# Attention scores made by pairs of key tiles, with the low half of the queries on half-array matmuls

## The chip, the cores and the metric

The kernel runs on the 8 cores of one Trainium2 chip, one image on each core; the cores share no data. A core has TensorE (PE: matmuls; its weight loads are listed as PEld), VectorE (DVE), ScalarE (ACT), GpSimd (POOL) and SyncE (SP, which issues most transfers). They run side by side, each in its own program order, and wait for each other by semaphores. Matmuls write to PSUM banks of 128 x 512 fp32 numbers, which ScalarE and VectorE read. The metric is the device time of the slowest core in microseconds.

## The reference: what is computed

For each of 8 images, n = 2048 tokens of 512 channels, and 64 reduced channels:

```python
q = (x @ wq + bq).reshape(b, n, REDUCED)
k = (x @ wk + bk).reshape(b, n, REDUCED)
v = (x @ wv + bv).reshape(b, n, w)
energy = jnp.einsum('bnr,bmr->bnm', q, k)
attn = jax.nn.softmax(energy, axis=-1)
out = jnp.einsum('bnm,bmd->bnd', attn, v).reshape(b, c, h, w)
out = out @ wo + bo
return out + x
```

All of it is fp32.

## The kernel before, in words

**Precision.** TensorE multiplies fp32 numbers in a rounded form (fp32r). So each operand is split into a high part (rounded) and a low part (what is left), and a product is the sum of high x high, high x low and low x high: three matmuls into the same PSUM bank (`product3`, lines 712 to 716, used for the weights, the projections and the values).

**Stages.** The queries of an image are cut into 4 units of 512 (`NU`), the keys into 16 tiles of 128 (`NT`). First wv and wo are multiplied into one 512 x 512 matrix. Phase 1 goes over the 16 key tiles: `make_v(t)` makes the values of a tile (12 matmuls), at t = 1, 4, 7 and 11 (`KQ_AT`) `project_kq` makes the keys and queries of a unit of 512 tokens, and the scores of the first unit are put in between, as the table `SCORES_P1` says. Then each unit u has 16 steps m: in a step the probabilities of key tile m weigh the values into four output banks (`weigh_high`: 8 matmuls, `weigh_low`: 4), and in the first 10 steps the scores of unit u + 1 are made ahead, as the table `SCORES_P2` says. In step 12 `spread_row` brings the row of maxima of the next unit to all partitions.

**Scores before.** Keys and queries have 64 channels, half the array's rows. `k_hl` holds the high keys in rows 0 to 63 and the low keys in rows 64 to 127; `q_hh` holds the high queries twice, `q_ll` the low queries twice. So a matmul of `k_hl` and `q_hh` over 128 rows is high x high plus low x high, and one of `k_hl` and `q_ll` is high x low plus low x low. Each key tile takes these two full matmuls (`scores`, lines 767 and 768) into one of two banks `s_ps`, in turn.

**Around them.** After a projection ScalarE writes the high parts (`kq_high`, line 418, three pieces of 64 x 512), then VectorE the low ones (`kq_low`, line 527, three pieces). PE waits in `k_ready` and `kq_ready` for both counts. ScalarE copies finished scores to SBUF (`keep_scores`, line 433), which frees the bank (semaphore `s_kept`), VectorE takes the running maximum (line 549), later subtracts the maximum of a query (line 584), ScalarE makes the exponential twice (lines 441 and 442, rounded and in full), and VectorE makes the low part (line 591) and the sum over keys (line 605). VectorE finishes a unit's output out of the four output banks (line 639), which frees them for the next unit (`s_o_free`). The order on each engine is the order in which the code is written; there is no scheduler.

Of the kernel before, what the change touches and what calls it, by code (L numbers as in the profile page):

```python
# [28 lines left out]
def attention_block(nc, x, xT, wkq, bkq_dram, wvT, bv, wo, bo, out):  # L29
# [4 lines left out]
    ALU = mybir.AluOpType  # L34
    ACT = mybir.ActivationFunctionType
    AX = mybir.AxisListType
    P = 128

    N, D = x.shape
    R = wkq.shape[1] // 2  # L40
# [30 lines left out]
    FIRST = 0  # L71
# [4 lines left out]
    KQ_AT = {1: 0, 4: 1, 7: 2, 11: 3}  # L76
    SPLIT_AT = {0: 2, 1: 3, 4: 4, 5: 5, 7: 6, 9: 7}
    LATE_QUERY = 5
    SCORES_P1 = [(), (), (0,), (1,), (2, 3), (4,), (5, 6), (7,), (8,), (9,), (10, 11), (12, 13), (14, 15), (), (), ()]
    BIAS_AT = 4  # L80
    BIAS_V = 6
    SPREAD_V = 13


    SCORES_P2 = [(12, 0), (1, 2), (3, 4), (5,), (13, 6), (7,), (14, 8), (9,), (15, 10), (11,),
                 (), (), (), (), (), ()]
    ORDER_P2 = [t for tiles in SCORES_P2 for t in tiles]
    BLOCKS_AT = 9
# [3 lines left out]
    with ExitStack() as ctx:  # L92
# [164 lines left out]
        def read(ap):  # L257

            return ap.bitcast(fp32)

        def unit_cols(u):
            return slice(u * CH, (u + 1) * CH)

        def place(u, t):

            return ring[:, t if t < LATE else t + u % 2 * TPU, :]


        def tiles(u):
            return u * NT  # L270
# [116 lines left out]
        @block.scalar  # L387
        def _(act):

            act.wait_ge(s_wo_in[0], 16)  # L390
            nc.scalar.copy(wvwo_hi[:, 1, :], w_in[:, 1, :]).then_inc(s_wvwo_hi, 1)
            act.wait_ge(s_wv_in[0], 16)
            nc.scalar.copy(wvwo_hi[:, 0, HEAD:D], w_in[:, 0, HEAD:D]).then_inc(s_wvwo_hi, 1)
            for k in range(1, KT):
                act.wait_ge(s_wv_in[k], 16)
                nc.scalar.copy(wvwo_hi[:, 2 * k, :], w_in[:, 2 * k, :]).then_inc(s_wvwo_hi, 1)
                act.wait_ge(s_wo_in[k], 16)
                nc.scalar.copy(wvwo_hi[:, 2 * k + 1, :], w_in[:, 2 * k + 1, :]).then_inc(s_wvwo_hi, 1)
            act.wait_ge(s_wkq_in, 16)
            nc.scalar.copy(wkq_hi[:, :, :], wkq_in).then_inc(s_wkq_hi, 1)  # L400

            def x_high(c, h):

                if c == 0 and h == 0:
                    act.wait_ge(s_xt_head, 16)
                elif h == (c == 0):
                    act.wait_ge(s_xt_in[c % SLOTS], 16 * (c // SLOTS) + 16)
                    if c >= 4:
                        act.wait_ge(s_v_ps, TPU * (c // 2 - 1))
                ks = slice(h * KH, (h + 1) * KH)  # L410
                nc.scalar.copy(chunk_parts(c)[0][:, ks, :], xt_src(c)[:, ks, :]).then_inc(s_xt_hi, 1)

            def kq_high(p):

                s = unit_cols(p)
                act.wait_ge(s_kq_ps, p + 2)
                for dst, src in ((k_hl[0:R, s], 0), (q_hh[R:P, s], R), (q_hh[0:R, s], R)):
                    nc.scalar.activation(dst, kq_ps[p % 2][src:src + R, :], ACT.Identity,
                                         bias=bkq[src:src + R, :]).then_inc(s_kq_hi, 1)

            def v_high(t):
                act.wait_ge(s_v_ps, t + 1)
                nc.scalar.copy(v_hi[:, t, :], o_ps[t % TPU][:, :]).then_inc(s_v_hi, 1)  # L423

            def keep_scores(u, k, t):

                if u > 0 and t < LATE:
                    act.wait_ge(s_less, tiles(u - 1) + t + 1)
                if u == FIRST and t % 2 == 1 and t < 2 * KT:

                    act.wait_ge(s_bias_part, max(1, t - 1))
                act.wait_ge(s_s_ps, tiles(u) + k + 1)
                nc.scalar.copy(place(u, t), s_ps[k % 2][:, :]).then_inc(s_kept, 1)  # L433

            def exps(n):

                if n >= DEPTH and held(n) < 0:
                    act.wait_ge(*used(n - DEPTH))
                act.wait_ge(s_less, n + 1)
                i = n % DEPTH  # L440
                nc.scalar.activation(hi_of(n)[:, :], prob[i][:, :], ACT.Exp).then_inc(s_prob_hi, 1)  # L441
                nc.scalar.activation(prob[i][:, :], prob[i][:, :], ACT.Exp).then_inc(s_prob, 1)  # L442

            for h in range(2):
                x_high(0, h)
            for t in range(KT):
                act.wait_ge(s_w_ps, t + 1)
                nc.scalar.copy(w_hi[:, t, :], o_ps[t][:, :]).then_inc(s_w_hi, 1)
            for h in range(2):
                x_high(1, h)  # L450
            act.wait_ge(s_bkq_in, 16)


            for t in range(NT):
                if t in KQ_AT:
                    kq_high(KQ_AT[t])
                if t == NT - 1:
                    exps(0)
                v_high(t)
                if t == NT - 1:  # L460
                    exps(1)
                for k in SCORES_P1[t]:
                    keep_scores(FIRST, k, k)
                if t in SPLIT_AT:
                    for h in range(2):
                        x_high(SPLIT_AT[t], h)
                if t == BIAS_AT:
                    act.wait_ge(s_bias_part, 2 * KT)
                    nc.scalar.copy(bias_hi[:, :], bias_part[:, :]).then_inc(s_bias_hi, 1)


            for u in range(NU):
                for m in range(NT):
                    ahead = tiles(u) + m + DEPTH - 1

                    if ahead < NU * NT and m > 0:
                        exps(ahead)
                    if u < LAST:
                        for t in SCORES_P2[m]:
                            keep_scores(u + 1, ORDER_P2.index(t), t)  # L480
                    if m == 0:
                        exps(ahead)

        @block.vector
        def _(dve):
# [33 lines left out]
            def kq_low(p, keys=True, queries=True):  # L519

                s = unit_cols(p)
                parts = [(k_hl[R:P, s], k_hl[0:R, s], 0, 1)] if keys else []
                if queries:
                    parts += [(q_ll[R:P, s], q_hh[R:P, s], R, 3), (q_ll[0:R, s], q_hh[R:P, s], R, 3)]
                for dst, hi, r, n in parts:
                    dve.wait_ge(s_kq_hi, 3 * p + n)
                    nc.vector.scalar_tensor_tensor(out=dst, in0=kq_ps[p % 2][r:r + R, :], scalar=bkq[r:r + R, :],
                                                   in1=read(hi), op0=ALU.add,
                                                   op1=ALU.subtract).then_inc(s_kq_lo, 1)

            def v_low(t):

# [178 lines left out]
        def _(pe):  # L711
# [6 lines left out]
            def project_kq(p, cols=slice(0, CH)):  # L718

                pe.wait_ge(s_xt_lo, 4 * p + 4 if cols.stop == CH else 1)  # L720
                if p >= 2:
                    pe.wait_ge(s_kq_hi, 3 * (p - 1))
                    pe.wait_ge(s_kq_lo, 3 * (p - 1))
                if p == 3:
                    pe.wait_ge(s_bias, 1)
                hi, lo = xt_parts(p)
# [6 lines left out]

            def kq_ready(p):

                pe.wait_ge(s_kq_hi, 3 * (p + 1))
                pe.wait_ge(s_kq_lo, 3 * (p + 1))

            def k_ready(t):

                pe.wait_ge(s_kq_hi, 3 * (t // TPU) + 1)
                pe.wait_ge(s_kq_lo, 3 * (t // TPU) + 1)

            def make_v(t, between=None):

# [13 lines left out]
                    if between and k in between:  # L759
                        between[k]()  # L760

            def scores(u, k, t):

                if k >= 2:
                    pe.wait_ge(s_kept, tiles(u) + k - 1)
                s = slice(t * P, (t + 1) * P)
                nc.tensor.matmul(s_ps[k % 2][:, :], k_hl[:, s], q_hh[:, unit_cols(u)], start=True, stop=False)  # L767
                nc.tensor.matmul(s_ps[k % 2][:, :], k_hl[:, s], q_ll[:, unit_cols(u)], start=False,  # L768
                                 stop=True).then_inc(s_s_ps, 1)

            def spread_row(u):

# [56 lines left out]
            for t in range(NT):  # L829
                if t in KQ_AT:  # L830
                    project_kq(KQ_AT[t], slice(XC if t == 1 else 0, CH))
                make_v(t, {0: lambda: spread_row(FIRST)} if t == NT - 1 else None)
                for k in SCORES_P1[t]:
                    if k == 0:
                        kq_ready(0)
                    k_ready(k)
                    scores(FIRST, k, k)
                if t == BIAS_V:

                    kq_ready(1)  # L840
# [14 lines left out]
            for u in range(NU):  # L855
# [4 lines left out]
                for m in range(together):  # L860
                    ahead = SCORES_P2[m] if u < LAST else ()

                    for t in ahead[:-1] if m == 0 else ahead:
                        scores(u + 1, ORDER_P2.index(t), t)
                    if u < LAST and m == ROW_AT:
                        spread_row(u + 1)
                    pe.wait_ge(s_prob_hi, tiles(u) + m + 1)
                    for j in range(TPU):
                        if m == 0:
                            pe.wait_ge(s_o_free, frees(u) - TPU + j + 1)  # L870
                        weigh_high(u, m, j, o_parts(u, j))
                        if m == 0 and j == 0 and ahead:
                            scores(u + 1, ORDER_P2.index(ahead[-1]), ahead[-1])
                    pe.wait_ge(s_prob_lo, tiles(u) + m + 1)
                    for j in range(TPU):
                        mm = weigh_low(u, m, j, o_parts(u, j))
# [45 lines left out]
```

## Time and profile before

| what | value |
|---|---|
| time before, median of 2 runs | 304.63 us (304.46 to 304.8) |
| profiled execution | 305.12 us |
| its span, slowest core (core 2) | 303.3 us |
| spans of all cores | 281.0 to 303.3 us |
| PE busy | 298.0 us (98%), 1265 matmuls |
| PEld busy | 248.6 us (82%) |
| DVE busy | 230.2 us (76%) |
| ACT busy | 141.1 us (47%) |

Times in the profile are microseconds from the start of the span on the slowest core unless a row says ns. A matmul's start is observed and its end is modelled, so the step from one start to the next tells more than the duration; weight loads (PEld) lie beside matmuls. The granted clock is the share of TensorE's full clock that a stretch was granted. L767 is line 767 of the kernel; names such as s_ps<-q_hh,k_hl say what is written and what is read.

### The profile page before, as it was taken

The numbers are of one execution on the slowest core, as the hardware profiler recorded it, in microseconds if no ns is written. First come the engines' busy times: TensorE is split into PE (matmuls) and PEld (weight loads), VectorE is DVE, ScalarE is ACT, GpSimd is POOL, SyncE is SP. The second block draws the span as 40 slices with busy tenths as digits, with TensorE's granted clock in tenths as the row PEclk, the third lists the DMA queues.
The fourth block names the chain that finished last, engine by engine and source line by source line (L and its number), as shares of the span: only waits on it lengthen the run. The fifth ranks groups of instructions, "written<-read, shape, count | busy, mean of one in ns | idle before, by whom it ended". The sixth has DMA issues, their size and how long they took to land.

```text
span 303.3 us, 3637 instructions; the slowest of 8 cores (281.0 to 303.3 us)
## 1 busy us (share of the span) xinstructions
PE 298.0 (98%) x1265; PEld 248.6 (82%) x1265; DVE 230.2 (76%) x405; ACT 141.1 (47%) x251; POOL 15.4 (5%) x20
## 2 busy tenths in 40 slices
PE   8999999999999999999999999999999999999995
PEld 6788888888888888888888888888888887888885
DVE  3577167663669879797997779999988999999912
ACT  3557375545437444433364454436554532566200
POOL 1000831200000000000001000000100000000000
PEclk9988888888888888888888899999999999999999
DMA  7978302960000000000046300005640000200022
GB/s 164 292 271 253 95 0 73 164 113 0 2 0 0 0 0 2 1 0 0 19 176 163 61 2 0 0 0 185 153 80 0 2 0 18 122 2 0 0 71 69
DMA packets 7268, 19.37 MB, mean 64 GB/s; under 512 B 849, under 2 KB 1873, under 8 KB 6354
## 3 DMA queue, kind: packets, MB, share of 16 engines
q1 hardware_dynamic: 5138, 14.95, 15.4%
q0 software_dynamic: 2112, 4.19, 8.1%
q8 instruction: 10, 0.16, 0.2%
q14 instruction: 8, 0.07, 0.1%
HBM read 10.75 MB, written 4.19 MB: 49 GB/s over the span
## 4 chain that ended last, share of the span: by engine, by line
PE 96%; DMA 2%; SPq 1%; ACT 0%; DVE 0%; issue 0%
PE o_ps L780 20%; PE o_ps L786 20%; PE o_ps L781 20%; PE o_ps L716 6%; PE o_ps L715 6%; PE o_ps L714 6%; PE s_ps L767 5%; PE s_ps L768 5%; DMA ring<-in_wo_dram 2%; PE max_ps L716 1%; PE max_ps L715 1%; PE max_ps L714 1%; PE sum_ps L714 1%; PE sum_ps L715 1%; PE sum_ps L716 1%; PE s_ps L786 1%
## 5 line engine op out<-in xcount | busy, mean ns | idle before, releaser
L780 PE MATMUL o_ps<-v_hi,prob_hi 128*128 128x512 f32 (+1 forms) x144 | 58.6, 407 | 0.0
L781 PE MATMUL o_ps<-v_lo,prob_hi 128*128 128x512 f32 (+1 forms) x144 | 58.1, 405 | 0.0
L441 ACT ACTIVATE prob_hi<-prob 128x512 fp32r<-128x512 f32 x36 | 22.8, 633 | 54.5 <-PE o_ps L786 44.9
L786 PE MATMUL o_ps<-v_hi,prob_lo 128*128 128x512 f32 (+1 forms) x144 | 41.4, 405 | 0.0
L549 DVE TENSOR_TENSOR key_max<-ring,key_max 128x512 f32<-128x512 f32 x56 | 38.5, 688 | 2.2
L433 ACT COPY ring<-s_ps 128x512 f32<-128x512 f32 x64 | 35.1, 579 | 5.4 <-PE s_ps L768 5.4
L780 PEld LDWEIGHTS o_ps<-v_hi,prob_hi 128*128 128x128 f32 x144 | 28.9, 201 | 6.8 <-DVE xnat L639 1.0
L781 PEld LDWEIGHTS o_ps<-v_lo,prob_hi 128*128 128x128 f32 x144 | 28.9, 201 | 5.7
L591 DVE TENSOR_TENSOR prob_lo<-prob,prob_hi 128x512 fp32r<-128x512 f32 x36 | 24.7, 687 | 11.6 <-ACT prob L442 11.5
L786 PEld LDWEIGHTS o_ps<-v_hi,prob_lo 128*128 128x128 f32 x144 | 28.6, 201 | 5.6
L780 PE MATMUL o_ps<-v_hi,xt_hi 128*128 128x512 f32 x72 | 29.0, 403 | 0.0
L781 PE MATMUL o_ps<-v_lo,xt_hi 128*128 128x512 f32 x72 | 28.9, 403 | 0.0
L767 PE MATMUL s_ps<-q_hh,k_hl 128*128 128x512 f32 x64 | 26.8, 419 | 0.0
L768 PE MATMUL s_ps<-q_ll,k_hl 128*128 128x512 f32 x64 | 26.8, 419 | 0.0
L442 ACT ACTIVATE prob<-prob 128x512 f32<-128x512 f32 x43 | 26.5, 615 | 0.0
L441 ACT ACTIVATE xt_hi<-xt_in 128x512 fp32r<-128x512 f32 x18 | 11.4, 633 | 31.1 <-PE o_ps L786 23.4
L605 DVE TENSOR_TENSOR key_sum<-key_sum,prob 128x512 f32<-128x512 f32 x37 | 25.3, 685 | 0.0
L534 DVE TENSOR_TENSOR v_lo<-o_ps,v_hi 128x512 fp32r<-128x512 f32 x16 | 11.1, 691 | 16.4 <-ACT v_hi L423 16.2
L423 ACT CAST v_hi<-o_ps 128x512 fp32r<-128x512 f32 x16 | 9.4, 587 | 27.1 <-PE o_ps L716 27.1
L786 PE MATMUL o_ps<-v_hi,xt_lo 128*128 128x512 f32 x72 | 20.6, 404 | 0.0
L639 DVE SCALAR_TENSOR_TENSOR xnat<-o_ps,inv_sum,xnat 128x512 f32<-128x512 f32 (+1 forms) x16 | 11.1, 731 | 8.9 <-PE o_ps L786 8.6
L780 PEld LDWEIGHTS o_ps<-v_hi,xt_hi 128*128 128x128 f32 x72 | 14.4, 200 | 2.9
(214 smaller groups left out, 539.4 us busy)
## 6 DMA issues: line engine op xcount, KB each, us to landing
xnat<-in_x_dram SPq DMA_DIRECT2D x4, 1024.0 KB, 5.9
xnat<-bias_row POOLq DMA_DIRECT2D x4, 1024.0 KB, 8.2
out_dram<-xnat SPq DMA_DIRECT2D x3, 1024.0 KB, 4.0
ring<-in_xT_dram SPq DMA_DIRECT2D x5, 512.0 KB, 5.9
ring<-in_wo_dram SPq DMA_DIRECT2D x4, 256.0 KB, 5.9
xt_in<-in_xT_dram SPq DMA_DIRECT2D x2, 512.0 KB, 4.1
ring<-in_wvT_dram SPq DMA_DIRECT2D x3, 256.0 KB, 5.9
out_dram<-xnat SPq DMA_DIRECT2D x3, 256.0 KB, 3.9
```

Of the source, the lines that this page charges most:

```text
L433: nc.scalar.copy(place(u, t), s_ps[k % 2][:, :]).then_inc(s_kept, 1)
L441: nc.scalar.activation(hi_of(n)[:, :], prob[i][:, :], ACT.Exp).then_inc(s_prob_hi, 1)
L442: nc.scalar.activation(prob[i][:, :], prob[i][:, :], ACT.Exp).then_inc(s_prob, 1)
L549: nc.vector.tensor_tensor(key_max[:, :], place(u, t), before, ALU.max).then_inc(s_key_max, 1)
L591: nc.vector.tensor_tensor(lo_of(n)[:, :], prob[n % DEPTH][:, :], read(hi_of(n)[:, :]), ALU.subtract).then_inc(s_prob_lo, 1)
L605: nc.vector.tensor_tensor(key_sum[:, :], before[:, :], prob[n % DEPTH][:, :], ALU.add).then_inc(s_key_sum, 1)
L714: nc.tensor.matmul(ps, stat_hi, mov_hi, start=first, stop=False)
L767: nc.tensor.matmul(s_ps[k % 2][:, :], k_hl[:, s], q_hh[:, unit_cols(u)], start=True, stop=False)
L768: nc.tensor.matmul(s_ps[k % 2][:, :], k_hl[:, s], q_ll[:, unit_cols(u)], start=False, stop=True).then_inc(s_s_ps, 1)
L780: nc.tensor.matmul(ps[:, cols], hi, v_hi[:, m, cols], start=m == 0, stop=False)
L781: nc.tensor.matmul(ps[:, cols], hi, v_lo[:, m, cols], start=False, stop=False)
L786: mm = nc.tensor.matmul(ps[:, cols], lo, v_hi[:, m, cols], start=False, stop=m == NT - 1)
```

## The change

Two key tiles, an even one and the odd one behind it, are taken as a pair. Each gets one full matmul as before (high x high plus low x high), into its own bank. The second product is now high keys x low queries only: a matmul of 64 rows for the even tile on rows 0 to 63 and one for the odd tile on rows 64 to 127. For that the odd tiles' high keys are also needed in rows 64 to 127 and their low keys move to rows 0 to 63: ScalarE writes the high keys of all tiles into the upper half, then those of odd tiles into the lower half, and VectorE writes the low keys of even tiles below and of odd tiles above, the latter over the high keys that it has read. In all this is four pieces instead of three on ScalarE, and two half pieces instead of one for the low keys on VectorE. The product low x low is dropped. The tables now name pairs, the counts of the waits follow, and in step 0 of a unit the two full matmuls stand ahead of the first output tile and the two halves behind it.

```diff
-    SCORES_P1 = [(), (), (0,), (1,), (2, 3), (4,), (5, 6), (7,), (8,), (9,), (10, 11), (12, 13), (14, 15), (), (), ()]
+    SCORES_P1 = [(), (), (), (0, 1), (2, 3), (4, 5), (6, 7), (), (8, 9), (), (10, 11), (12, 13), (14, 15), (), (), ()]
-    SCORES_P2 = [(12, 0), (1, 2), (3, 4), (5,), (13, 6), (7,), (14, 8), (9,), (15, 10), (11,),
+    SCORES_P2 = [(12, 13), (0, 1), (2, 3), (14, 15), (4, 5), (6, 7), (), (8, 9), (), (10, 11),
...
+        def key_tiles(ap, odd):
+            return ap.rearrange("p (a b i) -> p a b i", b=2, i=P)[:, :, odd, :]
...
-                for dst, src in ((k_hl[0:R, s], 0), (q_hh[R:P, s], R), (q_hh[0:R, s], R)):
-                    nc.scalar.activation(dst, kq_ps[p % 2][src:src + R, :], ACT.Identity,
-                                         bias=bkq[src:src + R, :]).then_inc(s_kq_hi, 1)
+                nc.scalar.activation(k_hl[0:R, s], kq_ps[p % 2][0:R, :], ACT.Identity,
+                                     bias=bkq[0:R, :]).then_inc(s_kq_hi, 1)
+                nc.scalar.activation(key_tiles(k_hl[R:P, s], 1), key_tiles(kq_ps[p % 2][0:R, :], 1), ACT.Identity,
+                                     bias=bkq[0:R, :]).then_inc(s_kq_hi, 1)
+                for dst in (q_hh[R:P, s], q_hh[0:R, s]):
+                    nc.scalar.activation(dst, kq_ps[p % 2][R:P, :], ACT.Identity,
+                                         bias=bkq[R:P, :]).then_inc(s_kq_hi, 1)
...
+                if keys:
+                    dve.wait_ge(s_kq_hi, 4 * p + 2)
+                    for odd, rows in ((0, slice(R, P)), (1, slice(0, R))):
+                        nc.vector.scalar_tensor_tensor(
+                            out=key_tiles(k_hl[rows, s], odd), in0=key_tiles(kq_ps[p % 2][0:R, :], odd),
+                            scalar=bkq[0:R, :], in1=key_tiles(read(k_hl[0:R, s]), odd), op0=ALU.add,
+                            op1=ALU.subtract).then_inc(s_kq_lo, 1)
...
-                pe.wait_ge(s_kq_hi, 3 * (t // TPU) + 1)
-                pe.wait_ge(s_kq_lo, 3 * (t // TPU) + 1)
+                pe.wait_ge(s_kq_hi, 4 * (t // TPU) + 2)
+                pe.wait_ge(s_kq_lo, 4 * (t // TPU) + 2)
...
-            def scores(u, k, t):
-
-                if k >= 2:
-                    pe.wait_ge(s_kept, tiles(u) + k - 1)
-                s = slice(t * P, (t + 1) * P)
-                nc.tensor.matmul(s_ps[k % 2][:, :], k_hl[:, s], q_hh[:, unit_cols(u)], start=True, stop=False)
-                nc.tensor.matmul(s_ps[k % 2][:, :], k_hl[:, s], q_ll[:, unit_cols(u)], start=False,
-                                 stop=True).then_inc(s_s_ps, 1)
+            def scores_full(u, k, t):
+
+                for i in range(2):
+                    if k >= 2:
+                        pe.wait_ge(s_kept, tiles(u) + k + i - 1)
+                    nc.tensor.matmul(s_ps[i][:, :], k_hl[:, (t + i) * P:(t + i + 1) * P], q_hh[:, unit_cols(u)],
+                                     start=True, stop=False)
+
+            def scores_halves(u, k, t):
+
+                for i in range(2):
+                    rows = slice(i * R, (i + 1) * R)
+                    nc.tensor.matmul(s_ps[i][:, :], k_hl[rows, (t + i) * P:(t + i + 1) * P], q_ll[rows, unit_cols(u)],
+                                     start=False, stop=True).then_inc(s_s_ps, 1)
```

How the rows stand on PE at the start of a unit, step 0 (o_ps0 to o_ps3 are the four output banks, s_ps0 and s_ps1 the two score banks). Before:

```order
L767 MATMUL s_ps0<-q_hh,k_hl 128x512
L768 MATMUL s_ps0<-q_ll,k_hl 128x512
L780 MATMUL o_ps0<-v_hi,prob_hi0 128x512 [waits s_o_free,s_prob_hi]
L781 MATMUL o_ps0<-v_lo,prob_hi0 128x512
L767 MATMUL s_ps1<-q_hh,k_hl 128x512
L768 MATMUL s_ps1<-q_ll,k_hl 128x512
L780 MATMUL o_ps1<-v_hi,prob_hi0 128x512 [waits s_o_free]
```

The same place on PE in the changed kernel, where L780 and L787 are the score matmuls and L799 and L800 the weighing:

```order
L780 MATMUL s_ps0<-q_hh,k_hl 128x512
L780 MATMUL s_ps1<-q_hh,k_hl 128x512
L799 MATMUL o_ps0<-v_hi,prob_hi0 128x512 [waits s_o_free,s_prob_hi]
L800 MATMUL o_ps0<-v_lo,prob_hi0 128x512
L787 MATMUL s_ps0<-q_ll,k_hl 128x512
L787 MATMUL s_ps1<-q_ll,k_hl 128x512
L799 MATMUL o_ps1<-v_hi,prob_hi0 128x512 [waits s_o_free]
```

As many matmuls as before, but the two of line 787 use 64 rows each, and they stand next to each other. In the other steps all four of a pair stand together, the two full ones first, each behind its wait for `s_kept`.

On ScalarE and VectorE the change shows behind a projection. VectorE at the last projection, before (line 534 is the low part of the values, line 549 the running maximum):

```order
L534 TENSOR_TENSOR v_lo<-o_ps2,v_hi 128x512 [waits s_v_hi]
L527 SCALAR_TENSOR_TENSOR k_hl<-sum_ps,bkq,k_hl 64x512 [waits s_kq_hi]
L549 TENSOR_TENSOR key_max<-ring,key_max 128x512 [waits s_key_max,s_kept] x2
L534 TENSOR_TENSOR v_lo<-o_ps3,v_hi 128x512 [waits s_v_hi]
L549 TENSOR_TENSOR key_max<-ring,key_max 128x512 [waits s_key_max,s_kept] x2
```

The same place on VectorE in the changed kernel:

```order
L547 TENSOR_TENSOR v_lo<-o_ps2,v_hi 128x512 [waits s_v_hi]
L533 SCALAR_TENSOR_TENSOR k_hl<-sum_ps,bkq,k_hl 64x2x128 [waits s_kq_hi]
L533 SCALAR_TENSOR_TENSOR k_hl<-sum_ps,bkq,k_hl 64x2x128
L562 TENSOR_TENSOR key_max<-ring,key_max 128x512 [waits s_key_max,s_kept] x2
L547 TENSOR_TENSOR v_lo<-o_ps3,v_hi 128x512 [waits s_v_hi]
L562 TENSOR_TENSOR key_max<-ring,key_max 128x512 [waits s_key_max,s_kept] x2
```

One piece of 512 elements has become two of 256, and the first of them waits for ScalarE's second piece instead of its first.

## Rows read from the trace of the kernel before

**Rows 1.** Spans and mean granted clock of all cores, two of them.

```profile
core 0: 281.2 us, clock 0.999
core 2: 303.3 us, clock 0.900
```

**Rows 2.** The page: busy us, share of span, instructions of each engine.

```profile
PE 298.0 (98%) x1265; PEld 248.6 (82%) x1265; DVE 230.2 (76%) x405; ACT 141.1 (47%) x251; POOL 15.4 (5%) x20
```

**Rows 3.** The page: the chain that ended last, by engine.

```profile
PE 96%; DMA 2%; SPq 1%; ACT 0%; DVE 0%; issue 0%
```

**Rows 4.** Waits of PE: us in total, times, longest us.

```profile
PE s_ps L792 <- DVE prob_hi L486: 1.2, 1, 1.2
PE o_ps L810 <- ACT v_hi L398: 0.5, 1, 0.5
PE o_ps L801 <- ACT v_hi L393: 0.2, 1, 0.2
```

**Rows 5.** Windows, line 767 alone: stretch, its length, busy us (count), clock, DMA, GB/s.

```profile
0.00:174.10 174.10, 18.62 (x43) 9.54 (x44) 0.83 0.31 81
174.10:253.00 78.90, 8.20 (x22) 3.81 (x21) 1.00 0.16 41
```

**Rows 6.** Timeline, PE, slow stretch: start us, us, engine, line, what; a pair's scores.

```profile
157.92 0.43 PE L767 MATMUL s_ps<-q_hh,k_hl 128*128 128x512 f32 x1
158.19 0.43 PE L768 MATMUL s_ps<-q_ll,k_hl 128*128 128x512 f32 x1
...
158.97 0.43 PE L780 MATMUL o_ps<-v_hi,prob_hi 128*128 128x512 f32 x1
```

**Rows 7.** Timeline, PE, fast stretch: a pair's scores.

```profile
207.58 0.39 PE L767 MATMUL s_ps<-q_hh,k_hl 128*128 128x512 f32 x1
207.81 0.39 PE L768 MATMUL s_ps<-q_ll,k_hl 128*128 128x512 f32 x1
...
208.49 0.39 PE L780 MATMUL o_ps<-v_hi,prob_hi 128*128 128x512 f32 x1
```

**Rows 8.** Timeline, PEld, last unit: weight loads under matmuls of 256 columns.

```profile
295.85 0.19 PEld L781 LDWEIGHTS o_ps<-v_lo,q_ll 128*128 128x128 f32 x1
295.97 0.19 PEld L786 LDWEIGHTS o_ps<-v_hi,q_ll 128*128 128x128 f32 x1
296.09 0.19 PEld L780 LDWEIGHTS o_ps<-v_hi,w_hi 128*128 128x128 f32 x1
```

**Rows 9.** Timeline, start of the last unit: a weight load behind a stop.

```profile
254.75 0.39 PE L786 MATMUL o_ps<-v_hi,xt_lo 128*128 128x512 f32 x1
254.86 0.19 PEld L780 LDWEIGHTS o_ps<-v_hi,prob_hi 128*128 128x128 f32 x1 [0.15 <-issue]
254.97 0.40 PE L780 MATMUL o_ps<-v_hi,prob_hi 128*128 128x512 f32 x1
```

**Rows 10.** Timeline: the last projection's keys and the first score of tile 12.

```profile
72.53 0.68 ACT L418 ACTIVATE k_hl<-sum_ps,bkq 64x512 fp32r<-64x512 f32 x1 [2.56 <-PE sum_ps L716]
...
73.25 0.74 DVE L527 SCALAR_TENSOR_TENSOR k_hl<-sum_ps,bkq,k_hl 64x512 fp32r<-64x512 f32 x1 [3.61 <-ACT k_hl L418]
...
75.48 0.43 PE L767 MATMUL s_ps<-q_hh,k_hl 128*128 128x512 f32 x1
```

**Rows 11.** Timeline, fast stretch: copies of a pair's scores, and the next pair.

```profile
209.44 1.05 ACT L433 COPY ring<-s_ps 128x512 f32<-128x512 f32 x2
...
211.21 0.39 PE L767 MATMUL s_ps<-q_hh,k_hl 128*128 128x512 f32 x1
```

**Rows 12.** Timeline: VectorE frees the output banks, PE starts the fourth.

```profile
202.98 2.73 DVE L639 SCALAR_TENSOR_TENSOR xnat<-o_ps,inv_sum,xnat 128x512 f32<-128x512 f32 x4
...
206.22 0.39 PE L780 MATMUL o_ps<-v_hi,xt_hi 128*128 128x512 f32 x1
```

**Rows 13.** Timeline: the maxima are ready, and PE spreads their row.

```profile
241.95 0.69 DVE L572 TENSOR_TENSOR wkq_hi<-neg_parts,own 128x512 fp32r<-128x512 f32 x1
...
243.84 0.40 PE L774 MATMUL sum_ps<-wkq_hi,ones_r 128*128 128x512 f32 x1
```

**Rows 14.** Windows: stretch, length, busy PE, PEld, DVE, ACT, POOL, clock, DMA, GB/s.

```profile
203.00:253.00 50.00, 50.00 (x222) 41.37 (x222) 46.32 (x81) 25.46 (x47) 1.28 (x1) 1.00 0.25 64
```

More of the change, by code:

```diff
@@ L521, in kq_low @@
                 s = unit_cols(p)
-                parts = [(k_hl[R:P, s], k_hl[0:R, s], 0, 1)] if keys else []
-                if queries:
[L524 to L529, printed above, removed]
+                if keys:
[5 more added lines that the diff above has]
+                            op1=ALU.subtract).then_inc(s_kq_lo, 1)
+                if queries:
+                    dve.wait_ge(s_kq_hi, 4 * p + 4)
+                    for rows in (slice(R, P), slice(0, R)):
+                        nc.vector.scalar_tensor_tensor(
+                            out=q_ll[rows, s], in0=kq_ps[p % 2][R:P, :], scalar=bkq[R:P, :],
+                            in1=read(q_hh[R:P, s]), op0=ALU.add, op1=ALU.subtract).then_inc(s_kq_lo, 1)
             def v_low(t):
@@ L721, in project_kq @@
                 if p >= 2:
-                    pe.wait_ge(s_kq_hi, 3 * (p - 1))
-                    pe.wait_ge(s_kq_lo, 3 * (p - 1))
+                    pe.wait_ge(s_kq_hi, 4 * (p - 1))
+                    pe.wait_ge(s_kq_lo, 4 * (p - 1))
                 if p == 3:
@@ L734, in kq_ready @@
             def kq_ready(p):
-                pe.wait_ge(s_kq_hi, 3 * (p + 1))
-                pe.wait_ge(s_kq_lo, 3 * (p + 1))
+                pe.wait_ge(s_kq_hi, 4 * (p + 1))
+                pe.wait_ge(s_kq_lo, 4 * (p + 1))
             def k_ready(t):
-                pe.wait_ge(s_kq_hi, 3 * (t // TPU) + 1)
-                pe.wait_ge(s_kq_lo, 3 * (t // TPU) + 1)
+                pe.wait_ge(s_kq_hi, 4 * (t // TPU) + 2)
+                pe.wait_ge(s_kq_lo, 4 * (t // TPU) + 2)
             def make_v(t, between=None):
@@ L832, in _ @@
                 make_v(t, {0: lambda: spread_row(FIRST)} if t == NT - 1 else None)
-                for k in SCORES_P1[t]:
+                for k in SCORES_P1[t][::2]:
                     if k == 0:
@@ L836, in _ @@
                     k_ready(k)
-                    scores(FIRST, k, k)
+                    scores_full(FIRST, k, k)
+                    scores_halves(FIRST, k, k)
                 if t == BIAS_V:
@@ L861, in _ @@
                     ahead = SCORES_P2[m] if u < LAST else ()
-                    for t in ahead[:-1] if m == 0 else ahead:
-                        scores(u + 1, ORDER_P2.index(t), t)
+                    for t in ahead[::2]:
+                        scores_full(u + 1, ORDER_P2.index(t), t)
+                        if m > 0:
+                            scores_halves(u + 1, ORDER_P2.index(t), t)
                     if u < LAST and m == ROW_AT:
@@ L872, in _ @@
                         if m == 0 and j == 0 and ahead:
-                            scores(u + 1, ORDER_P2.index(ahead[-1]), ahead[-1])
+                            scores_halves(u + 1, ORDER_P2.index(ahead[0]), ahead[0])
                     pe.wait_ge(s_prob_lo, tiles(u) + m + 1)
```

## The prediction

> **What bounds the kernel now.** I read the spans of all cores first. The time is that of the slowest core, and that is core 2 with 303.3 us at a mean granted clock of 0.900, where core 0 needs 281.2 us at 0.999 [rows 1]. The program is the same on both, so the 22 us between them are clock, and every price below must be taken on core 2. Next the engines' busy line: PE is busy for 298.0 of 303.3 us, DVE for 76% and ACT for 47% [rows 2]. A busy PE alone proves little, since ends of matmuls are modelled; so I read the chain that ended last, which is 96% PE [rows 3], and the waits of PE, which are three in number, all in the first 10 us, 1.9 us together [rows 4]. From then on PE never stands still: the kernel lasts as long as its matmuls follow each other. A matmul that is really gone shortens the run by its pace (start to start), whatever its modelled duration says.
>
> The pace has two values. Up to 174.1 us the granted clock is 0.81, from there on 1.00 [rows 5]. In the slow stretch the scores of two tiles start at 157.92, 158.19 and so on, and the matmul behind them at 158.97: 1.05 us for four, 0.262 each, while each is modelled as 0.43 long [rows 6]. In the fast stretch the four take from 207.58 to 208.49: 0.227 each, modelled as 0.39 [rows 7]. Of the 64 first matmuls of a tile (one for each key tile and unit), 43 start in the slow stretch and 21 behind it [rows 5] (the one that lies across the border is counted in both windows).
>
> **The change: what goes.** Before, a pair of key tiles takes four matmuls of 128 rows. After, it takes two of 128 rows and two of 64 rows, one on each half of the array, into two PSUM banks. If the two halves run at once, a pair lasts three paces instead of four, so each tile saves half a pace: 43 x 0.131 + 21 x 0.1135 = 5.63 + 2.38 = 8.0 us. If the clock rises at a fixed time and not at a fixed place, all 32 matmuls are saved at the fast pace: 32 x 0.227 = 7.3 us.
>
> No row of before shows a matmul on half the rows, so that the halves overlap is an assumption. The Trainium skill ("TensorE: Matmul & The Clock Gate", Part 3, The mechanism) says that matmuls on different row groups start about 4 ns apart; no run here shows it yet.
>
> **What comes in.** The array goes from whole to halves and back once for each pair, 64 switches in all, 43 at the slow clock and 21 at the fast one. The price of a switch is the unknown on which all hangs. Below, it is nothing: in all of before, the next weight load lies under the running matmul, and two loads fit under one matmul, since with matmuls of 256 columns loads follow each other every 0.12 us [rows 8] and the pace of a 512-column matmul is 0.227. It can't be a gain, as nothing else leaves the program. Above, it is this: the array has to be empty before the other division may begin, and only then are weights loaded. The tail of a matmul beyond its pace is 0.43 - 0.262 = 0.168 us slow and 0.39 - 0.227 = 0.163 fast [rows 6, 7], and a load without cover costs 0.11 (load at 254.86, matmul at 254.97 [rows 9]), 0.12 by [rows 8], thus 0.14 at the slow pace. So a switch costs at most 0.31 slow, 0.28 fast.
>
> I take one weight load for each pair, 0.14 or 0.12, that is 0.07 or 0.06 for a switch. The reason: the halves need two loads between two matmuls where one was needed so far, 0.24 us of loading against 0.227 of matmul, so the second half has no margin [rows 8] and either it or the first full matmul behind it will stick out; while the tail is a modelled number, so the part of the upper end that rests on it is the weaker. Price: 43 x 0.07 + 21 x 0.06 = 4.3 us. Net gain 8.0 - 4.3 = 3.7 us.
>
> The row of the 256-column matmuls shows loads hidden without any waiting [rows 8], but all with the array undivided. The Trainium skill ("TensorEngine Tiling (Array Packing)", Key Properties) says that changing the tiling mode, not just the tile, drains TensorE. By its word the price is at least the tail at each switch; that is the third rival below.
>
> **What is moved and costs nothing.** *Projections.* ScalarE makes one more piece of high keys (64 x 256) ahead of VectorE's low keys, and VectorE writes these in two pieces. The tightest place is the last projection: ScalarE starts at 72.53, VectorE is through at 73.25 + 0.74 = 73.99, and the first score of tile 12 starts at 75.48 [rows 10]. Pieces of 256 elements have no row; at the full price of 512, 0.68 and 0.74, the keys are ready at 75.41, still in time. The cover is the twelve matmuls of a value tile; without it the change would lose up to 1.4 us here. *Waiting for free banks.* The second pair waits for ScalarE's two copies: they start at 209.44, take 1.05 and end at 210.49, and the next pair starts at 211.21 [rows 11]. The 0.72 us of slack shrink by one pace to 0.49. *Start of a unit.* The scores between the first and the second output tile shrink from two matmuls to one pair of halves, so the last output bank is wanted at 205.99 instead of 206.22; VectorE frees it at 202.98 + 2.73 = 205.71 [rows 12]. *Row of maxima.* In step 9 VectorE now takes two tiles instead of one, 0.69 us more, ahead of the maximum; this was ready at 241.95 + 0.69 = 242.64 and used at 243.84 [rows 13], and step 9 itself grows by one pace, so about 0.7 us remain. No DMA is moved.
>
> **Sum.** The profiled execution took 305.12 us, its span 303.3; 305.12 - 3.7 = 301.4. It lies 0.49 above the median of the runs, 304.63; against that the forecast is **300.9 us**.
>
> **Rivals.** (1) *Switches are free.* For it: loads every 0.12 us, hidden in every row [rows 8]. Against: never two under one matmul. Gain 7.3 to 8.0: 296.6 to 297.3 us. (2) *The halves do not overlap.* Nothing in the trace speaks for overlap, since all 1265 matmuls use all rows. Then four paces stay four: 304.6 us. (3) *Each switch drains the array* and the next weights are still loaded in time: 43 x 0.168 + 21 x 0.163 = 10.6 us against 8.0 gained, 307.3 us. (4) *Each switch drains the array and loads only then*: 43 x 0.31 + 21 x 0.28 = 19.2 us against 8.0: 315.8 us, slower. For it: the load behind a stop does cost 0.11 [rows 9]. Against: in the undivided array loads are never held back by a running matmul. Its place is the border between full and half matmuls; it decides from half a pace per switch on, 0.13 us, and makes the kernel slower by 2% from 14.1 / 64 = 0.22 us. (5) *VectorE becomes the bound* where the clock is full: it is busy for 46.3 of 50 us there [rows 14], and 8 paces less make it 46.3 of 48.2. It would keep at most the 2.4 us of the fast part; the forecast would be 303.3 us. Against: the steps without scores are longer for PE than for VectorE.
>
> **Chances.** Two per cent is about what a measurement of this kernel can tell from no change: below 298.5 or above 310.7 us. Forecast (a switch costs 0.03 to 0.11) 0.34; free switches 0.25; no gain, by halves in turn or a price of half a pace or by VectorE, 0.12; drain alone 0.08; drain and load 0.21. So faster by over 2%: 0.25; within: 0.54; slower: 0.21. The range goes from just under the free case, 296.4, to 313.0: the last 3 us to the upper bound need the modelled tail to be real in full at every switch, and with what lies beside them hold about 1 in 10. The likeliest case alone spans 298.5 to 303.6.
>
> **What would show it.** In the changed kernel: the starts of the two half matmuls of a pair (together: they overlap; one pace apart: rival 2; 0.11 to 0.14: the second load sticks out); from the last full matmul to the first half and from the half to the matmul behind it (one pace: free; 0.1 more: load; 0.16 more: drain; 0.28 or more: both); waits of PE behind 10 us (none expected); VectorE's busy time in the fast stretch. I am wrong altogether if cores 2 and 3 are granted another clock than here: up to 22 us hang on that, in the changed kernel as in this one.

## The result, and the profile after

The changed kernel takes 310.27 us (median of 11 runs, 309.48 to 313.95), the kernel before on the same chip 304.81 us (10 runs). The ratio is 1.0181, with a 95% interval from 1.0158 to 1.0205: it got slower by 5.5 us. The forecast was 300.9 us, 3.7 us faster.

First the spans and clocks of all cores of the changed kernel, two of them, then its line of busy us by engine and the chain that ended last.

```profile
core 3: 288.5 us, clock 1.000
core 7: 308.2 us, clock 0.903
```

```profile
PE 302.7 (98%) x1265; PEld 238.1 (77%) x1265; DVE 231.7 (75%) x409; ACT 142.8 (46%) x255; POOL 15.4 (5%) x20
...
PE 96%; DMA 2%; SPq 1%; ACT 0%; DVE 0%; issue 0%
```

They answer to [rows 1 to 3]. Which cores are granted the lower clock differs between executions and chips; the experiments below ran on two other chips, on which all eight cores had the full clock in most executions and the kernel before takes 284.3 us, and there the times are medians of all executions, the ratios those of the executions at the full clock alone. As many matmuls as before, the same chain, and yet the span grew by 4.9 us on the slowest core and no less on cores with the full clock (281.2 us in [rows 1], 288.5 here). So the clock is not the cause. Busy time of PE grew with the span; busy time of PEld fell by 10.5 us, 7.0 of them because the loads of two halves lie side by side (line 787 keeps it busy for 6.40 us, line 768 before for 13.38). The first hint is in the waits, first those of PE, then the three largest of PEld (us in total, times, longest):

```profile
PE s_ps L811 <- DVE prob_hi L494: 1.2, 1, 1.2
PE o_ps L829 <- ACT v_hi L402: 1.0, 1, 1.0
PE o_ps L820 <- DVE v_hi L504: 0.5, 1, 0.5
```

```profile
PEld s_ps L787 <- issue: 12.3, 32, 0.4
PEld o_ps L799 <- ACT prob_hi L449: 3.7, 14, 0.3
PEld o_ps L799 <- ACT xt_hi L449: 1.6, 6, 0.3
```

PE itself waits three times, in the first 10 us and ahead of any score, as in [rows 4] (2.7 us in all, there 1.9). But ahead of the halves (line 787) the load unit stood still 32 times, once for each pair, for 12.3 / 32 = 0.38 us, with nothing to wait for that the profile shows ("issue"). The releasers named for line 799, the whole matmul behind the halves, are merely the last semaphores that this matmul asks for; the idle time has about the same length whichever is named (3.7 / 14 = 0.26, 1.6 / 6 = 0.27). The timeline of one pair in the slow stretch, PE and PEld, shows what happens:

```profile
157.23 0.43 PE L780 MATMUL s_ps<-q_hh,k_hl 128*128 128x512 f32 x1
157.60 0.55 PE L787 MATMUL s_ps<-q_ll,k_hl 64*128 64x512 f32 x2
158.08 0.55 PE L799 MATMUL o_ps<-v_hi,xt_hi 128*128 128x512 f32 x1
158.46 0.43 PE L800 MATMUL o_ps<-v_lo,xt_hi 128*128 128x512 f32 x1
```

```profile
157.60 0.21 PEld L787 LDWEIGHTS s_ps<-q_ll,k_hl 64*128 64x128 f32 x2 [0.41 <-issue]
158.08 0.21 PEld L799 LDWEIGHTS o_ps<-v_hi,xt_hi 128*128 128x128 f32 x1 [0.27 <-ACT prob_hi L449]
158.19 0.22 PEld L800 LDWEIGHTS o_ps<-v_lo,xt_hi 128*128 128x128 f32 x1
```

Between whole matmuls the next load starts when a matmul starts (158.46 in both lists). Here the second whole matmul of the pair starts at 157.23, and the load for the halves starts only at 157.60, 0.37 later, one pace of 0.262 and 0.11 more. Only then do the loads run, both halves' in one record of 0.21, with no other matmul started over them. The halves' row bears the time of the load as its start, so the way out is read from the loads: the load for line 799 starts at 158.08, and the next one, which starts with the matmul, at 158.19. An uncovered load is 0.11. So a border, the change from whole to half-array matmuls or back, costs 0.37 + 0.11 - 0.262 = 0.218 us. In the fast stretch it is the same picture:

```profile
211.77 0.39 PE L780 MATMUL s_ps<-q_hh,k_hl 128*128 128x512 f32 x1
212.09 0.19 PEld L787 LDWEIGHTS s_ps<-q_ll,k_hl 64*128 64x128 f32 x2 [0.35 <-issue]
...
212.52 0.19 PEld L799 LDWEIGHTS o_ps<-v_hi,prob_hi 128*128 128x128 f32 x1 [0.24 <-issue]
...
212.63 0.19 PEld L800 LDWEIGHTS o_ps<-v_lo,prob_hi 128*128 128x128 f32 x1
```

0.32 from matmul to load, 0.11 from load to matmul, less a pace of 0.227: 0.203 us. With the halves starting 0.11 behind 212.09, at 212.20, the way to 212.52 is again 0.32. Into the halves and out of them cost the same.

The sum: line 787 starts 42 times in the slow stretch and 22 times behind it, two halves for each pair, so as often as there are borders (windows on this line: length, busy of PE, of PEld, clock, DMA, GB/s).

```profile
0.00:174.00 174.00, 11.57 (x42) 4.35 (x42) 0.83 0.30 81
174.00:260.00 86.00, 5.51 (x22) 2.04 (x22) 1.00 0.14 37
```

Borders: 42 x 0.218 + 22 x 0.203 = 13.6 us. Paces saved: 42 x 0.131 + 22 x 0.1135 = 8.0 us. Net +5.6 us, against 5.5 measured. That they agree to 0.1 us is in part luck: the rows are given to 0.01 us, which is 0.6 us over 64 borders.

### The profile page after: what moved, and what is told of

The parts are those of the page before. It is cut to its first block, busy times and chain, and to the rows that moved or that the text cites. A ratio compares the mean times of both kernels' runs of the same rounds, so it can differ in the third digit from the quotient of the medians.

```text
span 308.2 us, 3637 instructions; the slowest of 8 cores (287.2 to 308.2 us)
## 1 busy us (share of the span) xinstructions
PE 302.7 (98%) x1265; PEld 238.1 (77%) x1265; DVE 231.7 (75%) x409; ACT 142.8 (46%) x255; POOL 15.4 (5%) x20
## 4 chain that ended last, share of the span: by engine, by line
PE 96%; DMA 2%; SPq 1%; ACT 0%; DVE 0%; issue 0%
PE o_ps L799 21%; PE o_ps L800 19%; PE o_ps L805 19%; PE o_ps L727 6%; PE o_ps L729 6%; PE o_ps L728 6%; PE s_ps L780 5%; PE s_ps L787 5%; DMA ring<-in_wo_dram 2%; PE sum_ps L727 1%; PE max_ps L729 1%; PE max_ps L728 1%; PE max_ps L727 1%; PE sum_ps L728 1%; PE sum_ps L729 1%; PE s_ps L805 1%
## 5 line engine op out<-in xcount | busy, mean ns | idle before, releaser
L799 PE MATMUL o_ps<-v_hi,prob_hi 128*128 128x512 f32 (+1 forms) x144 | 60.3, 419 | 0.0
L800 PE MATMUL o_ps<-v_lo,prob_hi 128*128 128x512 f32 (+1 forms) x144 | 58.0, 404 | 0.0
L441 ACT COPY ring<-s_ps 128x512 f32<-128x512 f32 x64 | 34.1, 585 | 9.8 <-PE s_ps L787 9.8
L799 PEld LDWEIGHTS o_ps<-v_hi,prob_hi 128*128 128x128 f32 x144 | 28.6, 199 | 10.4 <-ACT prob_hi L449 1.8
L604 DVE TENSOR_TENSOR prob_lo<-prob,prob_hi 128x512 fp32r<-128x512 f32 x36 | 24.7, 687 | 12.4 <-ACT prob L450 12.3
L800 PEld LDWEIGHTS o_ps<-v_lo,prob_hi 128*128 128x128 f32 x144 | 28.8, 200 | 5.1
L799 PE MATMUL o_ps<-v_hi,xt_hi 128*128 128x512 f32 x72 | 29.9, 416 | 0.0
L800 PE MATMUL o_ps<-v_lo,xt_hi 128*128 128x512 f32 x72 | 28.9, 403 | 0.0
L780 PE MATMUL s_ps<-q_hh,k_hl 128*128 128x512 f32 x64 | 21.4, 418 | 0.0
L799 PEld LDWEIGHTS o_ps<-v_hi,xt_hi 128*128 128x128 f32 x72 | 14.3, 199 | 4.7 <-ACT prob_hi L449 1.8
L604 DVE TENSOR_TENSOR xt_lo<-xt_in,xt_hi 128x512 fp32r<-128x512 f32 x18 | 12.4, 688 | 6.8 <-ACT xt_in L450 6.7
```

The costliest lines, as they stand in the source:

```text
L604: nc.vector.tensor_tensor(lo_of(n)[:, :], prob[n % DEPTH][:, :], read(hi_of(n)[:, :]), ALU.subtract).then_inc(s_prob_lo, 1)
L780: nc.tensor.matmul(s_ps[i][:, :], k_hl[:, (t + i) * P:(t + i + 1) * P], q_hh[:, unit_cols(u)], start=True, stop=False)
L799: nc.tensor.matmul(ps[:, cols], hi, v_hi[:, m, cols], start=m == 0, stop=False)
L800: nc.tensor.matmul(ps[:, cols], hi, v_lo[:, m, cols], start=False, stop=False)
```

## Experiments

The theory from these traces: the halves of a pair do overlap, and the border between whole and half-array matmuls eats more than they save. Each experiment is compared with the kernel before on its own chip, at 284.3 us; where an expectation names times of the chip of the record (304.8, 310.3, 318), its differences count, at the prices of the fast stretch. The kernel before takes 284.27 us on the chip of the first and the last experiment and 284.3 on that of the others, so their times can be set side by side.

**The changed kernel beside the kernel before, at the full clock.** No edit.

> The changed kernel once more, beside the kernel before on the chip of the other experiments, where all cores may have the full clock. Theory: 64 borders at 0.32 + 0.11 - 0.227 = 0.20 us (from the trace of the changed kernel in its fast stretch) against 32 paces of 0.227: 284.3 + 12.8 - 7.3 = 289.8 us, a ratio of 1.017 to 1.022 to the kernel before. Rival (the loss belongs to the lower clock of the slowest core): a ratio near 1.00.

Measured: 290.77 us against 284.27, ratio 1.0246 (1.0205 to 1.0287). The loss does not belong to the low clock. It is larger than expected: the ratio lies above 1.017 to 1.022, though its interval reaches into that. It is 6.5 us where the borders give 5.5, and the interval reaches down to 5.8. The trace has a part of the rest: from the first score of one ordinary step to that of the next are 3.83 us,

```profile
200.08 0.61 PE L780 MATMUL s_ps<-q_hh,k_hl 128*128 128x512 f32 x2
200.62 0.50 PE L787 MATMUL s_ps<-q_ll,k_hl 64*128 64x512 f32 x2
201.06 0.50 PE L799 MATMUL o_ps<-v_hi,xt_hi 128*128 128x512 f32 x1
201.39 0.40 PE L800 MATMUL o_ps<-v_lo,xt_hi 128*128 128x512 f32 x1
201.63 0.39 PE L799 MATMUL o_ps<-v_hi,xt_hi 128*128 128x512 f32 x1
...
203.91 0.61 PE L780 MATMUL s_ps<-q_hh,k_hl 128*128 128x512 f32 x2
```

where 16 paces of 0.227 were 3.63: 0.20 more, 32 times, is 6.4 us. Borders explain 2 x 0.203 - 0.227 = 0.18 of it; the rest sits in the whole matmuls right behind the border, which start 0.24 and 0.23 apart (201.39, 201.63) and not 0.227.

**Whole matmuls in the changed order.** All else of the change stays: the pairs, the waits, the pieces of keys, the order.

```diff
 def scores_halves(u, k, t):
...
-    rows = slice(i * R, (i + 1) * R)
+    rows = slice(0, P)
```

> The changed kernel with its order, its pairs, its waits and its pieces of keys, but all four score matmuls of a pair over 128 rows (so low keys x low queries is in again). Theory (the border between whole and half-array matmuls costs 0.22 us slow, 0.20 fast: emptying about 0.1 and an uncovered weight load about 0.11): no border is left and nothing is saved, 304.8 us, between 304.2 and 305.4. Rival (the loss is not on the array but in the new waits, the pieces of keys or the order by pairs): it stays near 310.3 us.

Measured: 284.22 us against 284.3, ratio 0.9999 (0.9973 to 1.0024). All that the change moves costs nothing that shows (the interval leaves 0.8 us at most), as the prediction had it; the loss is in the 64-row matmuls.

**One half alone.** Borders, but nothing to overlap.

```diff
 def scores_halves(u, k, t):
...
-    rows = slice(i * R, (i + 1) * R)
+    rows = slice(0, R) if i == 0 else slice(0, P)
```

> The changed kernel, but only the even tile's second product is a matmul of 64 rows, the odd tile's takes all 128. Theory: 64 borders at 13.8 us in all, and no pace saved, since a 64-row matmul alone lasts as long as one of 128: 304.8 + 13.8 = 318.6 us, between 317 and 320. Rival (the price is that of two weight loads that have to go in under one matmul, as the prediction took it): one load for each matmul again, so 304.8 to 306 us.

Measured: 296.67 us against 284.3, ratio 1.042 (1.0354 to 1.0486). 12.4 us for 64 borders is 0.193 us each, at the full clock, and the interval of the ratio allows 0.16 to 0.22; the trace of the changed kernel gave 0.203. (At the full clock the theory's sum is 284.3 + 64 x 0.203 = 297.3.) The rival, by which two loads under one matmul are the price, falls: here each matmul has one load, and it still costs all of it. In the loads of one pair both borders stand next to each other, with the single half between them:

```profile
201.59 0.18 PEld L787 LDWEIGHTS s_ps<-q_ll,k_hl 64*128 64x128 f32 x1 [0.35 <-issue]
202.02 0.19 PEld L787 LDWEIGHTS s_ps<-q_ll,k_hl 128*128 128x128 f32 x1 [0.25 <-issue]
202.13 0.19 PEld L799 LDWEIGHTS o_ps<-v_hi,prob_hi 128*128 128x128 f32 x1
```

**Both halves on the same rows.**

```diff
 def scores_halves(u, k, t):
...
-    rows = slice(i * R, (i + 1) * R)
+    rows = slice(0, R)
```

> The changed kernel, but both 64-row matmuls of a pair use rows 0 to 63, so they can't overlap (the odd tile then multiplies low keys by low queries, which leaves its high x low product out). Theory (in the changed kernel the halves overlap in full, and the borders eat the gain): one pace more for each pair, 310.3 + 8.0 = 318.3 us, between 317 and 320. Rival (the halves never overlapped): no change, 310.3 us.

Measured: 297.62 us against 284.3, ratio 1.0461 (1.0414 to 1.0508). Against the changed kernel at the full clock that is 6.85 us more, 0.21 for each pair, about one pace (0.227). So in the changed kernel the two halves ran at the same time, and here they don't. Their two loads now take 0.29 us, one behind the other, where those of the changed kernel take 0.19 (212.09):

```profile
201.30 0.29 PEld L787 LDWEIGHTS s_ps<-q_ll,k_hl 64*128 64x128 f32 x2 [0.35 <-issue]
```

**The halves twice.**

```diff
 def scores_halves(u, k, t):
-    for i in range(2):
+    for n in range(2):
+        for i in range(2):
...
```

> The changed kernel, but the two 64-row matmuls of a pair are issued twice in a row (first, second, first, second), so the product of high keys and low queries is added twice. No border is added. Theory (overlap, and inside the half-array stretch weight loads are covered as they are elsewhere): one pace more for each pair, 318.3 us, between 317.5 and 319. Rival 1 (halves in turn): two paces more, 326.3 us. Rival 2 (in the half-array stretch no load is covered): 318.3 + 32 x 0.11 to 0.14, 322 to 323 us.

Measured: 298.35 us against 284.3, ratio 1.0477 (1.0434 to 1.0519), 7.6 us above the changed kernel: 0.24 for a second couple, one pace. In turn it would have been two, and loads without cover between the couples would have added another 0.11 to 0.14. Neither shows:

```profile
202.03 0.30 PEld L788 LDWEIGHTS s_ps<-q_ll,k_hl 64*128 64x128 f32 x4 [0.35 <-issue]
202.69 0.19 PEld L802 LDWEIGHTS o_ps<-v_hi,prob_hi 128*128 128x128 f32 x1 [0.36 <-ACT prob_hi L449]
```

Four loads of 64 rows take 0.30 where one takes 0.18, and where two on the same rows take 0.29: two go side by side, and the other two add 0.12. From 202.03 to 202.69 are 0.66 us, against 0.43 in the changed kernel (212.09 to 212.52).

**A version from the theory: stay in halves.** If only the border costs, a stretch that stays on half-array matmuls should keep its pace. Steps 1 to 9 of the first three units run so: each weighing matmul of 128 rows becomes two of 64, lower rows into one output bank while the upper rows go into another, and the same with sides changed later. Semaphores keep the two sides off one bank. The scores of their 7 pairs take three couples each. All else is made with whole matmuls. The edit in short, its waits and conditions left out and comments added:

```diff
+def half_step(u, m, ahead, marks):
+    half_scores(u + 1, k, t, 0, q_hh)             # high x high: even tile on rows 0 to 63, odd on 64 to 127
+    half_scores(u + 1, k, t, 0, q_ll)             # high x low
+    first = half_weigh(u, m, 0, 0, False)         # banks 0 and 2, three couples
+    half_scores(u + 1, k, t, 1, q_hh)             # low x high, sides changed
+    second = half_weigh(u, m, 1, 0, False)        # banks 1 and 3
+    third = half_weigh(u, m, 0, 1, False)         # banks 2 and 0
+    half_weigh(u, m, 1, 1, True)                  # banks 3 and 1
...
+if u < LAST and 1 <= m <= HALF_TO:
+    marks = half_step(u, m, ahead, marks)
+    continue
```

> A version made after the theory: steps 1 to 9 of the first three units run on half-array matmuls throughout, the weighing too (each matmul of 128 rows split into two of 64, which run beside each other on different output banks), so that a unit has 2 borders and not 16, and the 7 pairs of these steps still take three paces each; all other scores are made with whole matmuls. Theory (only the border costs, and inside the half-array stretch couples keep the pace of 0.227): 3 units x (7 x 0.227 - 2 x 0.205) = 3.5 us less than before, a ratio near 0.988 (0.984 to 0.992). Rival (two matmuls and two loads for one pace are too many to start, by the 0.12 us from load to load of the rows of 256 columns): 0.24 for a couple, some 390 couples x 0.013 = 5 us more than theory, a ratio near 1.005 or above.

Measured: 281.43 us (median of 6) against 284.27, ratio 0.9908 (0.9874 to 0.9943): 2.8 us faster (1.6 to 3.6 by the interval), and faster than both kernels. The couples follow each other at the pace of whole matmuls, three score couples among the weighing:

```profile
195.67 0.39 PE L821 MATMUL s_ps<-q_hh,k_hl 64*128 64x512 f32 x2
195.89 0.39 PE L821 MATMUL s_ps<-q_ll,k_hl 64*128 64x512 f32 x2
196.12 0.39 PE L835 MATMUL o_ps<-v_hi,prob_hi 64*128 64x512 f32 x2
196.35 0.39 PE L835 MATMUL o_ps<-v_lo,prob_hi 64*128 64x512 f32 x2
196.57 0.39 PE L835 MATMUL o_ps<-v_hi,prob_lo 64*128 64x512 f32 x2
196.80 0.39 PE L821 MATMUL s_ps<-q_hh,k_hl 64*128 64x512 f32 x2
```

```profile
195.90 0.19 PEld L835 LDWEIGHTS o_ps<-v_hi,prob_hi 64*128 64x128 f32 x2
196.12 0.19 PEld L835 LDWEIGHTS o_ps<-v_lo,prob_hi 64*128 64x128 f32 x2
196.35 0.19 PEld L835 LDWEIGHTS o_ps<-v_hi,prob_lo 64*128 64x128 f32 x2
```

Each row of PE is a couple (x2), 0.227 behind the last, each with two loads under the couple ahead of it. The rival of 0.24 for a couple falls. Of the 3.5 us that the theory gave, 2.8 came, inside its range.

## Why the prediction was wrong, point by point

**What bounds the kernel: right.** PE's stream of matmuls sets the time before and after; no wait of PE was added behind the first 10 us. (The 0.83 of [rows 5] is the mean of the slow stretch, full clock at its start included; the 0.81 that the prediction names with it is granted from 12.5 us on, and no price hangs on it, as paces were read.)

**What goes, 8.0 us: right.** The halves overlap in full; running them on the same rows or twice costs one pace a pair. The Trainium skill's starts 4 ns apart ("TensorE: Matmul & The Clock Gate", Part 3, The mechanism) agree with the trace: the two starts share one row, 2 to 5 ns apart for the couples of the version in halves. Rival 2 is out.

**The price of a switch: this step failed.** The prediction took 0.07 or 0.06 us for a switch, 4.3 us in all; it is 0.218 or 0.203, 13.6 us, and this alone turns a gain of 3.7 into a loss of 5.6 by the sum, 5.5 measured. Its reason was wrong as well: two loads under one matmul were to stick out, but loads of 64 rows for different halves go side by side (four in 0.30 us), and a single half without a second load costs just as much. The 0.12 us between loads in [rows 8], from which the prediction took 0.24 for two, is the pace of the 256-column matmuls above them and no price of a load. What happens instead is the mechanism of rival 4: a stop first, by rival 4 the emptying of the array, and only then are weights loaded, under no cover, on the way in and on the way out. The rows show the stop; that it is the emptying they don't show by themselves. That rival gave 315.8 us because it took the modelled tail of a matmul, 0.168 or 0.163, for the time of emptying. Measured are 0.37 - 0.262 = 0.11 and 0.32 - 0.227 = 0.09. With these, and the load at 0.11 where the prediction had 0.14 and 0.12, rival 4 gives 304.6 + 13.6 - 8.0 = 310.2 us. The load's price itself stood in [rows 9], read right, and was charged once a pair instead of at each border.

The rule of the Trainium skill that the prediction set beside its rows ("TensorEngine Tiling (Array Packing)", Key Properties: changing the tiling mode drains TensorE) agrees with the trace: past the pace there are 0.09 to 0.11 us in which neither a load nor a matmul starts. It should have moved the likeliest case to rivals 3 and 4. The prediction held against rival 4 that loads are never held back by a running matmul in the undivided array. That was true there and said nothing of a border, which no row of before contains.

**What is moved and costs nothing: right.** The same order with whole matmuls takes 0.9999 of the time. VectorE did not become the bound (rival 5): in the fast stretch it is busy for a smaller share than in [rows 14],

```profile
200.00:250.00 50.00, 50.00 (x215) 37.91 (x214) 44.71 (x82) 24.75 (x46) 1.28 (x1) 1.00 0.24 64
```

**The range and the chances.** 310.27 lies inside 296.4 to 313.0 and far outside the likeliest case's own 298.5 to 303.6; it is inside only because the range was drawn up towards the draining rivals, not by the mechanism that was forecast. Slower by 1.8%, it falls into the class of "within 2%", for which the chance was 0.54, but its sign was forecast wrong: 0.21 was given to drain with load and 0.08 to drain alone.

## What to carry to other kernels

Matmuls on half the array's rows give their gain in full, but each border between whole and half cost about 0.2 us here, nearly a whole matmul of 512 columns: about half of it a stop, half a weight load that was not made ahead across the border. Count borders before paces: a couple that saves one pace and has two borders loses, and by these prices, an estimate that no run tried, two couples in a row would about break even (0.45 against 0.41) and more would gain. If banks allow it, turn the neighbours into halves too: the weighing ran on couples of 64 rows at the pace of whole matmuls, and the kernel that way is the fastest of all here.

## What the runs showed of the hardware that was not expected

- Loads of 64 rows for the two halves run side by side: four in 0.30 us, where two on the same rows take 0.29, and two for every couple at a pace of 0.227.
- The modelled end of a matmul says little of when the array is free for the other division: by the rows it lies 0.163 us beyond the pace, and the next load behind a border started 0.09 us beyond it.
- Right behind a border whole matmuls start 0.23 to 0.24 us apart for some matmuls instead of 0.227. The same slow paces follow the borders of the version in halves, but not those of one half alone (matmuls at 202.13, 202.36, 202.58, 202.81). So a border by itself does not bring them; what does stays open. It is 0.02 to 0.03 us for each pair.
- In both profiled executions of the record's chip the granted clock of the slower cores was 0.81 for 160 to 162 us and then 1.00 again: it rose at 174.1 and 174.3 us in the kernel before and between 169.6 and 172.7 us in the changed one, which had done less work by then, with PE busy in full on both sides of the rise. That the clock follows the time and not the place in the program is only read from these two, not tested.
